# Pausing one batch's expert tiles while another batch's quaternion norms run

## The chip, the cores and the metric

The kernel runs on one core of one Trainium2 chip. The metric is the device time of one execution in microseconds (us); the number quoted for a kernel is the median of its runs. The engines are TensorE (PE, matrix products), VectorE (DVE), ScalarE (ACT, functions read from tables), GpSimd (POOL) and SyncE (SP, which starts DMA transfers).

## What is computed

Four sequences (batches 0 to 3) of 512 tokens with 128 features pass through four layers, each of the form `x = x + layernorm(layer(layernorm(x)))`:

```python
x = x + ln(causal_attention_with_relative_bias(ln(x)))      # 16 heads of 8
x = x + ln(gated_ffn(ln(x)))                                # hidden 384, silu
x = x + ln(quaternion_attention(ln(x)))                     # q, k normed, 16 heads
x = x + ln(mixture_of_experts(ln(x)))                       # 8 experts of 512, top 2

def quat_norm(q, eps=1e-6):                # the "quaternion norms"
    r, i, j, k = split(q, 4)
    n = sqrt(r*r + i*i + j*j + k*k + eps)
    return concatenate([r/n, i/n, j/n, k/n])
```

Everything is fp32.

## The kernel before

The four batches are worked on as a pipeline. Every layer is a generator on each engine, and one function, `plan` (inside `build_sandwich`), yields the order in which the generators of all engines are advanced. There are six **rounds** (r = 0 to 5) of 64 **half steps** each. In round r the first attention of batch r, the ffn of batch r-1 and the quaternion attention of batch r-2 advance together; in the last two rounds there is no first attention left. Each engine executes its own share of the plan strictly in that order, and semaphores alone tie the engines to each other. A call `put(r, first, stage, b, n, every)` places n pieces of a stage at half steps first, first+every, and so on of round r; a first half step above 63 falls in the next round. Within one half step TensorE takes its piece of the quaternion attention ("Q") first, then the other pieces in the order in which `put` was called; ScalarE and VectorE also take "Q" first there.

The stages that matter here, in rounds 4 and 5:

- **Q**, the quaternion attention: one 128x512 score product on TensorE (line 1783) and one exponential on ScalarE (line 966) per half step, 64 of them in a batch. Q of batch 2 fills round 4, Q of batch 3 fills round 5. Two PSUM banks take turns, so the product of a half step waits for the exponential of two half steps before. Every fourth half step TensorE also does `values` (line 1798, 8 products). At the end of each quarter VectorE copies the result out of PSUM (line 1052), TensorE turns it (line 1662) and VectorE divides it (lines 1220, 1221). The first `values` of batch 3 waits for the last division of batch 2.
- **F** of batch 3 in round 4: the ffn, whose last 12 pieces, at half steps 39 to 50, are the projections for quaternion attention and the **quaternion norms**. For the keys, then for the queries: projection (line 1752) on TensorE; Identity and Square (lines 944, 945) on ScalarE; a product that adds up the four parts (line 1756); Ln and Exp(-x/2) (lines 950, 952) on ScalarE; three operations on VectorE (1293, 1052, 1296). Identity of the queries waits for VectorE to be done with the keys. Its layernorm pieces on VectorE lie at half steps 32 to 35 (lines 1087 to 1118). By hand, one ScalarE table set that holds Ln and Exp is loaded ahead (line 938).
- **N** of batch 1: projection, layernorm, router and the ranking of tokens by expert; its last 15 pieces run from half step 59 of round 4 to half step 9 of round 5. The ranking is a product (lines 1830, 1832) and a long chain of small VectorE operations (lines 1373 to 1391).
- **X** of batch 0: the **expert tiles**. 15 tiles of 128 rows, a pipeline four pieces deep, so NX = 19 pieces. Piece j transposes tile j (line 1844), runs the up product of tile j-1 (bias 1856, products 1859) and the down product of tile j-3 (1871) on TensorE; ScalarE does the tanh of tile j-2 (999) and the square of tile j-1 (1015); VectorE does four operations (1052, 1415, 1423, 1431), of which 1423 waits for the down product of the same piece and 1431 for the square of the same piece; GpSimd copies the weights of an expert (743 to 752). The pieces after the fourteenth are partly empty: piece 15 has no transpose, 16 has only a down product, tanh and two VectorE operations, 17 only a down product and one VectorE operation, 18 only a store.

The tanh at line 999 is in a table set other than the one loaded at line 938. Where a function is not in the set at hand, the compiler has put a table load ahead of it.

Of the kernel before, what the change touches and what calls it, by code (L numbers as in the profile page):

```python
# [16 lines left out]
def build_sandwich(nc, X, Wq, bq, Wk, bk, Wv, bv, Wo, bo, rel_key, w_gate, w_up, w_down,  # L17
# [55 lines left out]
    NX = NT + 4  # L73

    def plan(quat_first=False):

        SL = 2 * NST
        other = [[] for _ in range((B + 2) * SL)]

        def put(r, first, stage, b, n, every=1):  # L80
            if 0 <= b < B:
                for k in range(n):
                    other[r * SL + first + k * every].append((stage, b))

        for r in range(B + 2):
            a, f, q = r, r - 1, r - 2
            late = 2 if q >= 1 else 0
            put(r, 0, "Q", q - 1, 5)
            if a < B:
                put(r, 2, "R", a, 1)  # L90
                put(r, 14, "R", a, 1)
                put(r, 30, "R", a, 1)
            put(r, 0, "A", a - 1, 6)
            put(r, 6, "N", q - 1, 2)
            if a < B:
                put(r, 6 + late, "F", f, 1)
                put(r, 7 + late, "F", f, 4, 2)
                put(r, 16 + late // 2, "F", f, 2)
                put(r, 18 + late, "F", f, 14)
                put(r, 32 + late, "F", f, 4, 2)  # L100
                put(r, 40 + late, "F", f, 12)
            else:
                put(r, 8, "F", f, 5)
                put(r, 16, "F", f, 20)
                put(r, 39, "F", f, 12)
            if a == 0:
                put(r, 1, "W", 0, 46)
            if a + 1 < B:
                put(r, 41, "H", a + 1, 2, 2)
                put(r, 47, "H", a + 1, 10)  # L110
                put(r, 52, "R", a + 1, 1)
            for slot in (54, 57, 60, SL - 1):
                put(r, slot, "S", f, 1)
            if q - 1 == 0:
                put(r, 54, "N", 0, 10)
                put(r + 1, 1, "N", 0, 10)
            if q - 1 == 1:
                put(r, 51, "N", 1, 5)
                put(r, 59, "N", 1, 15)
                put(r, 30, "X", 0, NX, 2)  # L120
            if q - 1 == 2:
                put(r, 10, "N", 2, 5)
                put(r, 18, "N", 2, 15)
                put(r, 17, "X", 1, NX, 2)
                put(r, 33, "C", 0, 4, 3)
                put(r, 50, "C", 0, 4)
        for stage in "HHIHHIHHRHHIHHHH":
            yield (stage, 0)
        for r in range(B + 2):
            a, q = r, r - 2  # L130
            if a < B:
                yield ("A", a)
            for s in range(SL):
                now = [("A", a)] if a < B else []
                quat = [("Q", q)] if 0 <= q < B else []
                yield from quat + now if quat_first else now + quat
                yield from other[r * SL + s]
        yield from [("Q", LAST)] * 5
        for k in range(RANKED):
            yield ("N", LAST)  # L140
            if 2 <= k <= 6 or k >= RANKED - 2:
                yield ("X", LAST - 1)
        for k in range(NE):
            yield ("D", LAST)
            yield from [("X", LAST - 1)] * (3, 3, 3, 3, 0, 0, 0, 0)[k]
            yield from [("C", LAST - 2)] * (2, 2, 2, 2, 0, 0, 0, 0)[k]
            yield from [("C", LAST - 1)] * (0, 0, 0, 0, 0, 4, 2, 2)[k]
        yield ("D", LAST)
# [10 lines left out]
    for stage, b in plan():  # L159
        piece = met.get((stage, b), 0)  # L160
        met[stage, b] = piece + 1
        if piece in FILLS.get(stage, ()) and not up_apart(stage, b, piece):
            fill_no[stage, b, piece] = len(fill_no)
        if piece in TURNS.get(stage, ()):
            turn_no[stage, b, piece] = len(turn_no)
            if stage == "N" and b < LAST:
                scattered_by[len(turn_no)] = b + 1
# [5 lines left out]
    def take(stages, quat_first=False):  # L173

        begun = {}
        for stage, b in plan(quat_first):
            if stage in stages:
                if (stage, b) not in begun:
                    begun[stage, b] = stages[stage](b)
                next(begun[stage, b], None)  # L180
# [1765 lines left out]
```

## Time and profile before

| | |
|---|---|
| runs | 846.36 us median of 3 (845.75 to 848.46) |
| profiled execution, first to last instruction | 843.3 us |
| TensorE busy | 86% of the span |
| ScalarE, VectorE, GpSimd busy | 60%, 49%, 21% |
| mean granted TensorE clock | 0.964 of full |

The profiled execution is known by its span, 843.3 us; the runs are 3.1 us longer than that by their median. Each row below begins with the start of an instruction or group in us from the first instruction, then its length, its engine, its source line, its operation, what it writes and reads, and in brackets the idle time ahead of it with the instruction that ended that time. Half step s of round 4 begins, as used below, with the exponential (line 966) of that number on ScalarE: half step 0 at 495.4, 42 at 566.88, 50 at 589.58, 60 at 612.73, and half step 0 of round 5 at 619.69, 6 at 629.77.

### The profile page before, as it was taken

The numbers are of one execution on the slowest core, as the hardware profiler recorded it, in microseconds if no ns is written. First come the engines' busy times: TensorE is split into PE (matmuls) and PEld (weight loads), VectorE is DVE, ScalarE is ACT, GpSimd is POOL, SyncE is SP. The second block draws the span as 40 slices with busy tenths as digits, with TensorE's granted clock in tenths as the row PEclk, the third lists the DMA queues.
The fourth block names the chain that finished last, engine by engine and source line by source line (L and its number), as shares of the span: only waits on it lengthen the run. The fifth ranks groups of instructions, "written<-read, shape, count | busy, mean of one in ns | idle before, by whom it ended". The sixth has DMA issues, their size and how long they took to land. (4 is left out here: it accounts for less than half of the span.)

```text
span 843.3 us, 21050 instructions
## 1 busy us (share of the span) xinstructions
PE 722.7 (86%) x8145; PEld 511.0 (61%) x8145; DVE 413.5 (49%) x1389; ACT 509.2 (60%) x1075; POOL 178.1 (21%) x307
## 2 busy tenths in 40 slices
PE   5789997989889999888999978887787878689994
PEld 3678875757645756665566753464553655467763
DVE  4355536483153464216353654564955646531326
ACT  3455565576567686866768855558554556555331
POOL 7101020000100000010100004322424484136130
PEclk9899999999899999999999997989989999989997
DMA  4610410001510100511001302000421121101010
GB/s 116 210 14 5 155 8 5 5 2 33 163 17 2 18 2 15 153 30 17 13 6 47 106 26 74 23 22 19 149 75 42 44 70 29 40 28 48 19 38 25
DMA packets 72358, 40.43 MB, mean 48 GB/s; under 512 B 42726, under 2 KB 62140, under 8 KB 72132
## 3 DMA queue, kind: packets, MB, share of 16 engines
q1 hardware_dynamic: 70468, 35.81, 15.5%
q0 software_dynamic: 1536, 3.15, 1.3%
q8 instruction: 65, 1.06, 0.5%
q14 instruction: 33, 0.27, 0.1%
q10 hardware_dynamic: 256, 0.13, 0.1%
HBM read 20.98 MB, written 17.96 MB: 46 GB/s over the span
## 5 line engine op out<-in xcount | busy, mean ns | idle before, releaser
L966 ACT ACTIVATE late<-ps,j_bias 128x512 f32<-128x512 f32 x256 | 173.4, 693 | 122.1 <-PE ps L1783 112.1
L1235 DVE TENSOR_REDUCE neg_max<-ps 128x2 f32<-128x32 f32 (+31 forms) x128 | 90.4, 707 | 164.7 <-PE ps L1627 160.7
L1783 PE MATMUL ps<-q_heads,k_parts 128*128 128x512 f32 x256 | 130.1, 527 | 20.2 <-ACT late L966 15.6
L806 ACT ACTIVATE probsT<-ps 128x128 f32<-128x128 f32 (+3 forms) x271 | 102.7, 428 | 71.9 <-PE ps L1642 49.6
L892 ACT ACTIVATE probs<-ps,neg_max 128x16 f32<-128x16 f32 (+31 forms) x256 | 110.0, 491 | 11.8 <-DVE neg_max L1235 11.2
L1642 PE MATMUL ps<-ident,probs 128*128 128x128 f32 x640 | 96.8, 281 | 8.3 <-ACT probs L892 8.3
L670 POOL TENSOR_TENSOR q_wide<-qT,eighth_mask 128x1024 f32<-128x1024 f32 x16 | 31.3, 1955 | 289.8 <-PE ps L1627 161.8
L1642 PEld LDWEIGHTS ps<-ident,probs 128*128 128x128 f32 x640 | 75.6, 143 | 21.5 <-ACT probs L892 10.7
L1783 PEld LDWEIGHTS ps<-q_heads,k_parts 128*128 128x128 f32 x256 | 47.9, 195 | 66.1 <-ACT late L966 39.4
L1798 PE MATMUL ps<-late,v_two 128*9 128x512 f32 x512 | 70.0, 620 | 9.6 <-DVE late L1221 7.4
L1620 PE MATMUL ps<-kT_two,q_wide 64*64 64x262 f32 (+16 forms) x1024 | 73.0, 350 | 3.8 <-DMA q_rel<-q_by_token 2.0
L1623 PE MATMUL ps<-toep,q_rel 64*64 64x262 f32 (+16 forms) x1024 | 70.3, 336 | 0.0
L743 POOL COPY probsT<-w1T 128x512 f32 x45 | 28.7, 638 | 139.7 <-DVE probsT L1423 76.4
L1859 PE MATMUL ps<-probsT 128*128 128x128 f32 x360 | 50.0, 284 | 2.5 <-ACT probsT L806 1.6
L1859 PEld LDWEIGHTS ps<-probsT 128*128 128x128 f32 x360 | 48.5, 200 | 4.5 <-ACT probsT L806 2.0
L1871 PE MATMUL ps<-probsT 128*128 128x128 f32 x360 | 49.4, 282 | 1.7 <-DVE probsT L1423 1.7
L1620 PEld LDWEIGHTS ps<-kT_two,q_wide 64*64 64x64 f32 x1024 | 32.3, 138 | 29.2 <-issue 21.4
L1871 PEld LDWEIGHTS ps<-probsT 128*128 128x128 f32 x360 | 45.5, 198 | 3.1 <-issue 3.0
L716 POOL DMA_INDIRECT x_by_expert<-xn,row_no x24 | 23.3, 972 | 109.6 <-DVE row_no L1386 103.5
L1627 PEld LDWEIGHTS ps<-ahead_mask,ahead_pick 64*64 64x64 f32 x1024 | 41.6, 139 | 7.4
L1623 PEld LDWEIGHTS ps<-toep,q_rel 64*64 64x64 f32 x1024 | 40.7, 139 | 8.1 <-issue 0.4
L1655 PE MATMUL ps<-probsT,v_two 128*9 128x128 f32 x1280 | 39.6, 280 | 0.0
(272 smaller groups left out, 1154.2 us busy)
## 6 DMA issues: line engine op xcount, KB each, us to landing
k_parts<-k_half SPq DMA_DIRECT2D x16, 256.0 KB, 3.0
q_parts<-q_half SPq DMA_DIRECT2D x16, 256.0 KB, 4.1
k_parts<-k_parts SPq DMA_DIRECT2D x16, 256.0 KB, 2.9
q_heads<-q_parts SPq DMA_DIRECT2D x64, 64.0 KB, 2.0
x_by_expert<-q_heads SPq DMA_DIRECT2D x3, 960.0 KB, 7.7
probsT<-x_by_expert SPq DMA_DIRECT2D x45, 64.0 KB
y_by_expert<-probsT SPq DMA_DIRECT2D x45, 64.0 KB
q_rel<-q_by_token SPq DMA_DIRECT2D x128, 8.0 KB, 2.4
```

Source lines behind the costliest of these rows:

```text
L806: return nc.scalar.activation(o, i, ACT.Copy)
L892: nc.scalar.activation(probs[:, k, 0:L], ps[:, k, 0:L], ACT.Exp, bias=neg_max[:, n % 4, o:o + 1]).then_inc(exp_ready.sem, 1)
L966: nc.scalar.activation(head_probs[:, i % SLOTS, :], ps[:, banks[i % len(banks)], :], ACT.Exp, bias=j_bias[:]).then_inc(e2_ready.sem, 1)
L1235: nc.vector.tensor_reduce(neg_max[:, n % 4, :], ps[:, k:k + OCT, 0:QS * (n + 1)], axis=AXX, op=ALU.max, negate=True).then_inc(max_ready.se ...
L1620: mm(bank[:, nears[z]:ends[z]], q_wide[rows, t % 2, blocks[z], :, :], kT[rows, nears[z]:ends[z]], start=(not nears[z]), stop=False, skip_g ...
L1623: mm(bank[:, nears[z]:ends[z]], q_rel[rows, t % 2, blocks[z], :, :], toep[rows, S - ends[z] + nears[z]:S], start=False, stop=False, skip_g ...
L1627: last = mm(bank[:, L - QS:L], ahead_pick[rows, z, :, :], ahead_mask[rows, :], start=False, stop=True, skip_group_check=True)
L1642: last = nc.tensor.transpose(ps[:, turned_bank(b, n, o), c * P:(c + 1) * P], probs[:, k, c * P:(c + 1) * P], ident[:])
L1783: mm(ps[:, banks[i % R], :], k_parts[:, hg, kc * P:(kc + 1) * P], q_heads[:, hg % 2, g, :], start=True, stop=True).then_inc(s2_ready.sem, 1)
L1798: last = mm(ps[32 * g:32 * g + D + 1, QV, :], v2_two[:, b % 2, kc, hg * GH + g, :], head_probs[:, (GH * j + g) % SLOTS, :], start=(kc == 0 ...
L1859: last = mm(ps[:, 1 + m % 2, k * P:(k + 1) * P], wc[:, m % 4, k * P:(k + 1) * P], xgT[:, m % 2, :], start=(b == BY_GELU), stop=True, skip_ ...
L1871: last = mm(ps[:, AM, 0:P], hb[:, n % 3, m * P:(m + 1) * P], wc[:, (b * NT + n) % 4, W1 + m * P:W1 + (m + 1) * P], start=(m == 0), stop=(m ...
```

## The change

In round 4 the 19 pieces of X of batch 0 stood on every second half step from 30: 30, 32, ... 62 and then 0 and 2 of round 5. Now six pieces stand on 29, 31, ... 39, none on 40 to 47, and the other thirteen on 48, 50, ... 62 and then 0, 2, 4, 6 and 8 of round 5. No operation is added, removed or altered by hand; where ScalarE's tables must be loaded follows from the new order.

```diff
--- before.py
+++ after.py
@@ -117,7 +117,8 @@
             if q - 1 == 1:
                 put(r, 51, "N", 1, 5)
                 put(r, 59, "N", 1, 15)
-                put(r, 30, "X", 0, NX, 2)
+                put(r, 29, "X", 0, 6, 2)
+                put(r, 48, "X", 0, NX - 6, 2)
             if q - 1 == 2:
                 put(r, 10, "N", 2, 5)
                 put(r, 18, "N", 2, 15)
```

## Rows read from the trace of the kernel before

**Rows 1.** The page, part 1: busy time, share of the span, instructions.

```profile
PE 722.7 (86%) x8145; PEld 511.0 (61%) x8145; DVE 413.5 (49%) x1389; ACT 509.2 (60%) x1075; POOL 178.1 (21%) x307
```

**Rows 2.** By stretch: length; PE, PEld, DVE, ACT, POOL busy (count); granted clock, DMA, GB/s.

```profile
566.88:589.58 22.70, 17.17 (x112) 11.86 (x111) 8.56 (x19) 20.22 (x30) 6.58 (x15) 1.00 0.08 21
589.58:612.73 23.15, 18.48 (x133) 14.43 (x134) 21.50 (x72) 12.92 (x23) 9.17 (x20) 1.00 0.50 152
612.73:619.69 6.96, 6.14 (x46) 4.51 (x45) 3.75 (x11) 4.79 (x10) 0.00 (x0) 1.00 0.16 49
619.69:629.77 10.08, 8.03 (x46) 4.10 (x47) 5.86 (x39) 4.02 (x6) 2.92 (x3) 0.83 0.26 73
```

**Rows 3.** ScalarE in order of time, 567 to 589: start, length, line, operation.

```profile
567.46 0.68 ACT L944 ACTIVATE hid<-ps,qbias_col 128x512 f32<-128x512 f32 x1
...
568.74 1.28 ACT L999 ACT_TABLE_LOAD   x1
...
572.32 1.28 ACT L950 ACT_TABLE_LOAD   x1
573.62 0.69 ACT L950 ACTIVATE hid<-ps,eps_col 128x512 f32<-128x512 f32 x1
...
580.74 0.69 ACT L944 ACTIVATE hid<-ps,qbias_col 128x512 f32<-128x512 f32 x1 [2.34 <-DVE k_half L1296]
...
587.48 0.63 ACT L952 ACTIVATE hid<-hid 128x512 f32<-128x512 f32 x1
```

**Rows 4.** VectorE in order of time, 576 to 593.

```profile
578.20 0.69 DVE L1293 SCALAR_TENSOR_TENSOR hid<-hid 128x512 f32<-128x512 f32 x1
...
579.67 0.98 DVE L1296 TENSOR_TENSOR k_half<-hid,k_half 128x512 fp32r<-128x512 f32 x1
```

**Rows 5.** ScalarE in order of time, 452 to 470, one round earlier.

```profile
452.03 0.72 ACT L944 ACTIVATE hid<-ps,qbias_col 128x512 f32<-128x512 f32 x1
...
468.39 0.63 ACT L952 ACTIVATE hid<-hid 128x512 f32<-128x512 f32 x1
```

**Rows 6.** TensorE in order of time, 566 to 590.

```profile
577.63 0.47 PE L1856 MATMUL ps<-b_pick,b_tile 128*128 128x512 f32 x1 [1.25 <-DVE probsT L1415]
577.93 1.05 PE L1859 MATMUL ps<-probsT 128*128 128x128 f32 x8
578.82 1.06 PE L1871 MATMUL ps<-probsT 128*128 128x128 f32 x8
...
582.06 1.12 PE L1756 MATMUL ps<-hid,same_part 128*128 128x512 f32 x2 [1.94 <-ACT hid L945]
```

**Rows 7.** VectorE in order of time, 538 to 562.

```profile
541.46 0.89 DVE L1087 BATCH_NORM_STATS2 stats<-ps 128x6 f32<-128x128 f32 x4 [0.56 <-PE ps L1739]
...
545.43 0.69 DVE L1431 SCALAR_TENSOR_TENSOR probsT<-probsT,ps 128x512 f32<-128x512 f32 x1 [2.29 <-ACT probsT L1015]
546.04 0.19 DVE L1098 TENSOR_SCALAR root<-y_moments 128x4 f32<-128x4 f32 x1
...
556.31 0.29 DVE L1221 TENSOR_TENSOR late<-ps,den 128x128 f32<-128x128 f32 x1
...
557.51 0.68 DVE L1431 SCALAR_TENSOR_TENSOR probsT<-probsT,ps 128x512 f32<-128x512 f32 x1
```

**Rows 8.** TensorE in order of time, 545 to 570.

```profile
557.38 1.37 PE L1798 MATMUL ps<-late,v_two 128*9 128x512 f32 x8
```

**Rows 9.** TensorE in order of time, 619 to 631.

```profile
622.33 0.39 PE L1830 MATMUL ps<-head_T 128*128 128x40 f32 x2
...
627.12 1.89 PE L1798 MATMUL ps<-late,v_two 128*9 128x512 f32 x8 [1.92 <-DVE late L1221]
```

**Rows 10.** VectorE in order of time, 619 to 631.

```profile
622.11 0.68 DVE L1052 COPY late<-ps 128x512 f32<-128x512 f32 x1
623.62 0.19 DVE L1373 TENSOR_TENSOR router<-ps,steps 128x32 f32<-128x32 f32 x1 [0.84 <-PE ps L1832]
...
626.68 0.29 DVE L1221 TENSOR_TENSOR late<-ps,den 128x128 f32<-128x128 f32 x1
```

## The prediction

> **What bounds the kernel now.** I began with the busy times of the page, to see which engine has the least room: TensorE, at 86% of the span [rows 1]. Moving tiles within the last rounds changes nothing about its work, so the change can win only idle time of TensorE, and lose by making new idle time. I then cut rounds 4 and 5 into the stretches that the change treats differently [rows 2]. From half step 42 to 50 (22.70 us) ScalarE is busy for 20.22 us, 89%, and TensorE for 17.17. From 50 to 60 of round 4 ScalarE has room (12.92 of 23.15) and VectorE is the fullest (21.50). In the first six half steps of round 5 (10.08 us) TensorE is busy for 8.03 at a mean granted clock of 0.83, VectorE for 5.86, ScalarE for 4.02. Last I read each stretch in order of time, for who waits for whom.
>
> In the norm stretch the reader should see ScalarE changing its tables again and again. Line 999, a tanh of a tile, loads a table at 568.74; the Ln that follows needs another at 572.32, the Exp behind it a third [rows 3]; Ln and Exp of the queries load once more each. That is five loads of 1.30 us between half steps 42 and 50 (572.32 to 573.62 [rows 3]). The up product of a tile meanwhile waits 1.25 us for a VectorE operation that is itself late for its tanh [rows 6].
>
> **Part 1, the norm stretch without tiles.** Tiles 6, 7 and 8 leave half steps 42, 44 and 46 (piece 5 only moves from 40 to 39, and piece 6 now stands at 48). With no tanh in between, the set loaded by hand serves all Ln, Exp and exponentials; one load is left, ahead of the tanh at 48. One round earlier, where no tile stands, the same norms show no load at all, and take 452.03 to 469.02, 17.0 us, with first-attention work on ScalarE between [rows 5]. Here they now take 567.46 to 588.11, 20.65 us [rows 3].
>
> The new length, step by step: Identity and Square 1.3 (567.46 to 568.74 [rows 3]); the summing product 1.1 [rows 6], then 0.4 for the next score product and 0.6 for the exponential ahead of Ln, 2.1; Ln and Exp 1.3 without loads; VectorE's three operations from 578.20 to 580.65, 2.45 [rows 4], with a handoff 2.6; then again 1.3, 2.1 and 1.3 for the queries. Sum 12.0 us. From the last Exp to the exponential of half step 50 it is 1.5 us now (588.11 to 589.58); it becomes one load, tanh, square and an exponential, some 3.4. So 20.65 + 1.5 = 22.1 becomes 15.4: **6.7 us saved**. The bounds: with the 17.0 us of the round before [rows 5] only 1.7 is saved; with all exponentials of Q hidden, and nothing but the eight steps of the norms in the way, 9.6 us of norms, 9.1.
>
> The Trainium skill (ScalarE: Activation LUTs, What ACT_TABLE_LOAD costs) puts a switch at 1283 ns for the load and some 1380 ns more for a drain. The trace has the 1.28 us and then the next function 0.02 later, and no drain ahead of the load either. By the page the load left at half step 48 would cost 1.4 more and the sum below would be that much higher; by the rows it does not, and I take the rows.
>
> **Part 2, the tiles on odd half steps, 29 to 39.** The number of tiles ahead of the norms stays six, but the order in VectorE's queue turns round. Now the first statistics of the layernorm (half step 32) start at 541.46, while the first tile waits for its weights, and only then VectorE waits for the tile's square until 545.43 [rows 7]. Piece 1 moves to 31, ahead of the statistics, so VectorE waits first: its 1.4 us of statistics (541.46 to 542.8) fall behind 546.04. Piece 2 gets ahead of the second layernorm step (1.3 us), and piece 3 ahead of Q's division at half step 36 (2.0 us, from 556.60 to 558.19 [rows 7]). That makes 4.7 us of VectorE work ahead of a division for which TensorE's `values` waits; they follow it at 557.38, 0.8 us after [rows 7, 8]. The root chain, stretched to 2.6 us by GpSimd's copies now, is shorter by 0.9 when it comes later, and 0.8 is slack; some more hides in waits for the tiles' own products. From there the order of TensorE's work is the same. I take **2.1 us lost**, between 0 (VectorE's waits absorb it) and 4.7.
>
> **Part 3, what is moved to the end.** A full tile is 2.4 us of TensorE (577.63 to 579.88 and a transpose [rows 6]). Half steps 48 to 58 keep a full tile each and cost the same. At half step 62 piece 13 is full where 16 was nearly empty: an up product of 1.36 and a square of 0.6 more, of which the wait ahead of the new round hides about half; **0.9 lost** by half step 0 of round 5. There piece 14 stands instead of 17: VectorE's three further operations hold back the ranking product, now at 622.33 [rows 9], by **1.7**. Behind it stands piece 15, up and down, **2.3** on TensorE, where there was nothing.
>
> Now VectorE's order decides. It takes the operations of piece 15 ahead of Q's copy at half step 2 and the ranking chain at 3, and piece 16 ahead of the division at 4. Of piece 15's operations two have to wait for TensorE's products of the same piece (0.3 + 0.7). So what VectorE does after TensorE has finished half step 2 is today 623.62 to 626.97, 3.35 us [rows 10]; it becomes 1.0, the copy of 0.7 that is hidden now (622.11 [rows 10]), the chain of 3.35 and 1.0 for piece 16, 6.0 in all, **2.7 more**. `values` of batch 3 waits for that: it waits 1.92 us today [rows 9], and will wait about 3. Last, piece 17 puts a down product of **0.9** at half step 6. Sum: 0.9 + 1.7 + 2.3 + 2.7 + 0.9 = **8.5 us lost**. The bounds: if TensorE's work alone counts, it is 7.1 us more (three tiles of 2.4) less the 1.9 of idle time and about 0.5 at half step 62, and 2.5 less if the low clock that follows the wait is avoided (`values` takes 1.89 us there, 1.37 in part at low clock at 557.38 [rows 8, 9]), so 2.2; if piece 17 also falls into the low clock, 9.4.
>
> GpSimd's weight copies move with the tiles; they run ahead by up to four tiles, and the pause lets them. SP's loads and stores of rows and its sends of batch 3's norms keep their order from half step 48 on, and the scatter of batch 1 follows the ranking chain as before: its price is in the sum. Nothing later in round 5 is free of what is late at half step 6, as Q, N and X there follow in order, and the tail is one chain.
>
> **Sum.** 2.1 - 6.7 + 8.5 = +3.9 us on a span of 843.3, 847.2. The runs lie 3.1 above the span, and the forecast is 846.4 + 3.9 = **850.3 us**. A measurement of this kernel can tell about 0.3% (2.5 us) from no change.
>
> **The rivals.**
> - *It evens out* (no change). TensorE's work is conserved and each tile costs its 2.4 us wherever it stands; the odd half steps cost nothing, and VectorE's longer queue hides beside TensorE's longer one: 0 - 6.7 + 7.1 = +0.4, 846.8. For it speaks that both halves are near TensorE's price of a tile. Against it, VectorE's in-order queue behind piece 15, which today already ends last there.
> - *ScalarE was the bound, and the next round has room* (faster). Four loads of 1.30 fewer and three tiles of 1.2 us of ScalarE less in a stretch where it is 89% busy; in round 5 the tiles fill TensorE's wait of 1.92 us and keep its clock up. -6.7 + 2.2 with the odd half steps free: -4.5, 841.9. It decides if VectorE's division at half step 4 comes before TensorE is through with piece 16. The Trainium skill (Perfetto Trace Analysis, Identifying the Most-Contended Engine) says to relieve the engine with the highest occupancy within a regime first, and by that rule this is the outcome. Against it: the relief moves the work to a place where another engine ends last.
> - *The clock falls in the norm stretch* (slower still). Without tiles TensorE has some 10 us of work in 15 there, and waits 2.5 us in one piece for the keys. At 557.38 and 627.12 products that followed such waits ran at the lower of the two clocks, 1.2 GHz instead of 2.4 [rows 8, 9]. The summing product, the first tile after the pause and `values` at half speed give +3: 853.3. Against it, the clock stayed at 1.00 through the waits of 1.94 and 1.25 us of the stretch today [rows 2, 6].
>
> **Chances.** The forecast 0.50, the clock rival 0.12, evening out 0.24, faster 0.14. So slower by over 0.3% 0.62, within it 0.24, faster 0.14. The forecast's own range is 848.9 to 853. The whole range goes from 844.0, which takes in evening out and a part of the way to the faster case, to 855.0, the clock rival with a piece 17 at low clock; it leaves out most of the faster case and little above.
>
> **What would show it.** Right: one table load where there were five, norms of some 12 us from the first Identity to the last Exp, half step 42 some 2 us late, half step 50 some 4.6 us early and half step 6 of round 5 3 us or more late, with `values` of batch 3 waiting for the division (line 1221) for 2.5 us or more. Wrong: norms over 15 us; half step 42 on time; or `values` waiting under 1 us, as then VectorE is not behind, and the faster case is near. It would also be wrong if the order of small waits in half steps 50 to 60, which I take as unchanged, came out otherwise.

## The result and the profile after

The changed kernel takes **850.17 us**, the median of 17 runs (846.15 to 855.71), against 845.75 for the kernel before in as many; the ratio is **1.0048, interval 1.0032 to 1.0064**. It is slower by 0.5%, as forecast (850.3). That the two times differ by only 0.1 us is luck: the forecast added 3.9 us to 846.4, the median of three runs, and the 17 runs of before have a median 0.6 lower. The measured step is 4.1 us by the ratio and 4.4 by the medians.

The profiled execution is the slowest of the 17: 853.5 us from first to last instruction, 10.2 over the profile of before. So the two profiles can't be compared by their ends. I compare by **offsets**: the time of an event counted from the end of the ffn's down products in round 4 (541.42 before, 541.69 after), less the same before. A plus is later. An event is meant by its start, a division by its end. Single profiles differ in offset by up to 1 us ahead of the norms without any edit there: at the Identity of the keys it is -0.8 and -1.0 in two profiles below (the pause with even half steps; the exponential in place of the tanh) whose order up to there is that of before.

The page's busy times, as [rows 1]:

```profile
PE 731.1 (86%) x8145; PEld 518.1 (61%) x8145; DVE 414.8 (49%) x1389; ACT 504.4 (59%) x1071; POOL 177.6 (21%) x307
```

The same four stretches as [rows 2], with the same half steps at their ends: 42 to 50 and 50 to 60 of round 4, 60 to the start of round 5, and its half steps 0 to 6.

```profile
570.90:586.45 15.55, 11.92 (x57) 5.97 (x58) 3.02 (x7) 12.11 (x19) 0.00 (x0) 0.89 0.02 5
586.45:609.42 22.97, 19.58 (x134) 15.69 (x135) 21.32 (x72) 12.81 (x22) 9.18 (x20) 0.93 0.52 160
609.42:617.75 8.33, 7.51 (x58) 5.90 (x58) 5.17 (x15) 5.48 (x11) 4.23 (x9) 1.00 0.14 44
617.75:633.18 15.43, 11.69 (x81) 8.11 (x80) 9.52 (x46) 6.79 (x12) 4.44 (x8) 0.94 0.21 60
```

The norm stretch is 15.55 us where it was 22.70, and ScalarE in it is busy for 12.11 of that, 78% instead of 89. Half steps 0 to 6 of round 5 are 15.43 where they were 10.08. TensorE is busy there for 11.69 us instead of 8.03 and idle for 3.7 instead of 2.1: more work, and more waiting as well.

ScalarE in the norm stretch, answering [rows 3]:

```profile
571.48 0.68 ACT L945 ACTIVATE hid<-ps,qbias_col 128x512 f32<-128x512 f32 x1
...
575.56 0.68 ACT L951 ACTIVATE hid<-ps,eps_col 128x512 f32<-128x512 f32 x1
...
578.91 0.69 ACT L945 ACTIVATE hid<-ps,qbias_col 128x512 f32<-128x512 f32 x1
...
582.93 0.63 ACT L953 ACTIVATE hid<-hid 128x512 f32<-128x512 f32 x1
583.58 1.28 ACT L1000 ACT_TABLE_LOAD   x1
```

From the first Identity to the last Exp it is 12.07 us instead of 20.65, and the only table load behind the first Identity is the one ahead of the first tanh after the norms.

VectorE and then TensorE ahead of it, answering [rows 7] and [rows 8]:

```profile
545.81 0.69 DVE L1432 SCALAR_TENSOR_TENSOR probsT<-probsT,ps 128x512 f32<-128x512 f32 x1 [3.69 <-ACT probsT L1016]
546.41 0.89 DVE L1088 BATCH_NORM_STATS2 stats<-ps 128x6 f32<-128x128 f32 x4
...
559.28 0.29 DVE L1222 TENSOR_TENSOR late<-ps,den 128x128 f32<-128x128 f32 x1
```

```profile
559.72 1.90 PE L1799 MATMUL ps<-late,v_two 128*9 128x512 f32 x8 [2.66 <-DVE late L1222]
```

The statistics (line 1088 here) now begin only when line 1432 has had the tile's square, at 546.41 instead of 541.46; the division ends at 559.57, offset +2.7, and `values` waits 2.66 us for it, starts at offset +2.1 and then runs at the lower clock, 1.90 us (granted clock 0.50 from 559.72 to 561.62).

TensorE and VectorE at the start of round 5, answering [rows 9] and [rows 10]:

```profile
621.73 0.39 PE L1831 MATMUL ps<-head_T 128*128 128x40 f32 x2 [0.25 <-DVE head_T L1366]
...
624.04 1.06 PE L1872 MATMUL ps<-probsT 128*128 128x128 f32 x8
...
630.84 1.58 PE L1799 MATMUL ps<-late,v_two 128*9 128x512 f32 x8 [2.15 <-DVE late L1222]
...
632.94 1.87 PE L1872 MATMUL ps<-probsT 128*128 128x128 f32 x8
```

```profile
625.14 0.29 DVE L1424 SCALAR_TENSOR_TENSOR probsT<-probsT,ps 128x128 f32<-128x128 f32 x1 [1.70 <-PE ps L1872]
625.35 0.68 DVE L1432 SCALAR_TENSOR_TENSOR probsT<-probsT,ps 128x512 f32<-128x512 f32 x1
625.94 0.68 DVE L1053 COPY late<-ps 128x512 f32<-128x512 f32 x1
626.54 0.18 DVE L1374 TENSOR_TENSOR router<-ps,steps 128x32 f32<-128x32 f32 x1
...
630.40 0.29 DVE L1222 TENSOR_TENSOR late<-ps,den 128x128 f32<-128x128 f32 x1
```

These rows show the queue: line 1424 waits for the down product of piece 15 (624.04 to 625.10), then come 1432 and the copy that used to be hidden, and only then the ranking chain, which TensorE's product had made ready at 622.98. The chain starts 3.5 us later behind the ranking product than before: 2.1 of it until the down product of piece 15 ends, 1.4 in the VectorE operations behind that. The division then follows the start of the chain after 4.15 us instead of 3.35, with the two operations of piece 16 between. `values` waits 2.15 us for the division.

The offsets, with those of a second profile of the same kernel (label e1_after_again) beside my sum:

| event | forecast | after | again |
|---|---|---|---|
| Identity of the keys | +2.1 | +3.8 | +4.8 |
| division at half step 52, past the norms | -4.6 | -3.4 | -3.2 |
| ranking product, round 5 | -2.0 | -0.9 | -0.5 |
| division at half step 4, round 5 | +3.0 | +3.5 | +3.9 |
| batch 2's normed rows (line 1119) | +3.9 | +2.4 | +3.6 |

### The profile page after: what moved, and what is told of

It reads as the page before. It is cut to its first block and busy times, and to the rows that moved or that the text cites. A ratio compares the mean times of both kernels' runs of the same rounds, so it can differ in the third digit from the quotient of the medians.

```text
span 853.5 us, 21046 instructions
## 1 busy us (share of the span) xinstructions
PE 731.1 (86%) x8145; PEld 518.1 (61%) x8145; DVE 414.8 (49%) x1389; ACT 504.4 (59%) x1071; POOL 177.6 (21%) x307
## 5 line engine op out<-in xcount | busy, mean ns | idle before, releaser
L893 ACT ACTIVATE probs<-ps,neg_max 128x16 f32<-128x16 f32 (+31 forms) x256 | 110.0, 491 | 13.7 <-DVE neg_max L1236 13.1
L1860 PE MATMUL ps<-probsT 128*128 128x128 f32 x360 | 54.4, 301 | 2.4 <-ACT probsT L807 1.6
L1860 PEld LDWEIGHTS ps<-probsT 128*128 128x128 f32 x360 | 53.4, 218 | 4.7 <-ACT probsT L807 2.0
L1872 PE MATMUL ps<-probsT 128*128 128x128 f32 x360 | 51.7, 291 | 1.5 <-DVE probsT L1424 1.5
L1872 PEld LDWEIGHTS ps<-probsT 128*128 128x128 f32 x360 | 48.3, 208 | 2.8 <-issue 2.7
```

The source lines that it names most:

```text
L893: nc.scalar.activation(probs[:, k, 0:L], ps[:, k, 0:L], ACT.Exp, bias=neg_max[:, n % 4, o:o + 1]).then_inc(exp_ready.sem, 1)
L1860: last = mm(ps[:, 1 + m % 2, k * P:(k + 1) * P], wc[:, m % 4, k * P:(k + 1) * P], xgT[:, m % 2, :], start=(b == BY_GELU), stop=True, skip_ ...
L1872: last = mm(ps[:, AM, 0:P], hb[:, n % 3, m * P:(m + 1) * P], wc[:, (b * NT + n) % 4, W1 + m * P:W1 + (m + 1) * P], start=(m == 0), stop=(m ...
```

## The experiments

Each was timed in turns with the kernel before on the same chip; a ratio stands with its interval. They are in the order in which they ran. The diffs are shortened; in those of "Pieces 15 to 18 later" and "VectorE alone on even half steps" a minus is a line of the changed kernel, in the others a line of the kernel before.

**The changed kernel again.** 

> The changed kernel once more, for a second profile. My sum (lead-in of the odd half steps +2.1, norms -6.7, end of round 4 and start of round 5 +8.5) expects 3 to 5 us over the kernel before. The profile shown with the result ran 10 us longer than that of the kernel before, most of it after half step 6 of round 5; if that part belongs to the change, this profile shows it again, if it is the spread of single executions, it is gone and round 5 from half step 16 on is within 2 us of before.

850.46 us; 1.0061 (1.0039 to 1.0082). Its profile is 848.6 us long. The offsets of the table agree with the first profile within 1.2 us. From the normed rows of batch 2 to the end it is 197.3 us, in the first profile 205.9, before 198.3. So the extra 7.6 us there are not in every execution of this kernel; they are the spread of single executions, as the second theory had it.

**The odd half steps alone.** 

> Pieces 0 to 5 on half steps 29 to 39, the others where they were before (42 to 66): the lead-in alone. My sum expects +2.1 us (the profile of the changed kernel had half step 41 late by 3.3), that is 847.5 to 849.5. The rival in which VectorE's waits absorb the turned-round order expects no change.

```diff
-                put(r, 30, "X", 0, NX, 2)
+                put(r, 29, "X", 0, 6, 2)
+                put(r, 42, "X", 0, NX - 6, 2)
```

851.59 us; 1.0063 (1.0040 to 1.0086): about 5 us, over my figure. In its profile the offset is +2.7 at the division of half step 36 and +3.8 at the Identity of the keys, and is 3.8 or 3.9 at every later event of the table. `values` after the division, the row that answers [rows 8]:

```profile
561.06 1.46 PE L1799 MATMUL ps<-late,v_two 128*9 128x512 f32 x8 [2.67 <-DVE late L1222]
```

So moving six pieces by one half step costs as much as the whole change did. The rival in which it costs nothing is out.

**The pause with even half steps.** 

> Pieces 0 to 5 on 30 to 40 as before, the pause from 41 to 47, the others as in the changed kernel: the change without the odd half steps. My sum expects the changed kernel less 2.1 to 3.3 us, about 1 to 2 over before, with the same 12 us of norms and the same late division in round 5. If the odd half steps cost nothing this is as slow as the changed kernel; if round 5 had room for the tiles it is some 4 us faster than before.

```diff
-                put(r, 30, "X", 0, NX, 2)
+                put(r, 30, "X", 0, 6, 2)
+                put(r, 48, "X", 0, NX - 6, 2)
```

845.30 us; 1.0005 (0.9974 to 1.0036), the same as before as far as this timing can tell. ScalarE's first Identity and last Exp:

```profile
570.86 0.68 ACT L945 ACTIVATE hid<-ps,qbias_col 128x512 f32<-128x512 f32 x1
...
581.51 0.63 ACT L953 ACTIVATE hid<-hid 128x512 f32<-128x512 f32 x1
```

The norms take 11.3 us. Offsets: 0.0 at the division of half step 36, -8.8 past the norms, -6.2 at the ranking product, -1.9 at the division of round 5, -2.1 at the normed rows. Between the Identity of the keys and the division past the norms the pause gives 8.0 us, and up to the division of round 5 6.9 are lost again: the pause by itself is nearly even, and the odd half steps made the loss.

**Pieces 15 to 18 later.** 

> The changed kernel with pieces 15 to 18 on half steps 5, 7, 9 and 11 of round 5 instead of 2, 4, 6 and 8, behind the division for which values of batch 3 waits. If VectorE's in-order queue is what costs (my sum), the ranking chain and the division no longer have the operations of pieces 15 and 16 ahead of them: values waits 2 us or less and the kernel is 2 to 3 us faster than the changed one. If only TensorE's work counts, it is the same as the changed one.

```diff
-                put(r, 48, "X", 0, NX - 6, 2)
+                put(r, 48, "X", 0, 9, 2)
+                put(r + 1, 5, "X", 0, NX - 15, 2)
```

846.28 us; 1.0011 (0.9987 to 1.0035), 4 us faster than the changed kernel. VectorE's copy, the first of the ranking chain and the division, then `values` on TensorE:

```profile
623.01 0.69 DVE L1054 COPY late<-ps 128x512 f32<-128x512 f32 x1
624.53 0.19 DVE L1375 TENSOR_TENSOR router<-ps,steps 128x32 f32<-128x32 f32 x1 [0.83 <-PE ps L1834]
...
627.59 0.29 DVE L1223 TENSOR_TENSOR late<-ps,den 128x128 f32<-128x128 f32 x1
```

```profile
628.03 1.90 PE L1800 MATMUL ps<-late,v_two 128*9 128x512 f32 x8 [1.92 <-DVE late L1223]
```

The copy is hidden again, the wait is 1.92 us as in [rows 9], and from ranking product to division nothing is lost (offset -0.4 at both; +4.3 between them in the changed kernel). The tiles' TensorE work behind it fits in: offset -0.1 at the normed rows. The theory that only TensorE's work counts is out, as that work is the same. The edit takes TensorE's products of pieces 15 and 16 out of the way together with VectorE's operations, so how the 4.3 us divide between the two is read from the rows of the changed kernel above (2.1 and 2.2) and was not tried by itself.

**No table loads, tiles in place.** 

> The kernel before, with the tiles where they were, but the last batch's norms use a tanh in place of the Ln and do without the table set loaded by hand (so that part of the result is left out of this kernel): no table load at all between half steps 41 and 50. It asks how much of the gain in the norm stretch is table loads and how much is the tiles. Six loads of 1.3 us go. If ScalarE bounds the stretch, the norms are 5 to 6.5 us shorter (14 to 15.5 instead of 20.65) and the kernel 5 to 7 us faster; if TensorE's tile work bounds it (17 us of work in 22.7), 3 us or less.

```diff
-                nc.scalar.preload_act_table_set("natural_log_exp_and_others")
+                if b < LAST:
+                    nc.scalar.preload_act_table_set("natural_log_exp_and_others")
...
-                    nc.scalar.activation(lin_sq, bank7, ACT.Ln, bias=eps_col[:])
+                    nc.scalar.activation(lin_sq, bank7, ACT.Ln if b < LAST else ACT.Tanh, bias=eps_col[:])
```

838.48 us; 0.9915 (0.9893 to 0.9938), 7 us faster.

```profile
567.27 0.68 ACT L945 ACTIVATE hid<-ps,qbias_col 128x512 f32<-128x512 f32 x1
...
576.56 0.69 ACT L945 ACTIVATE hid<-ps,qbias_col 128x512 f32<-128x512 f32 x1 [1.12 <-DVE k_half L1297]
...
580.60 0.63 ACT L953 ACTIVATE hid<-hid 128x512 f32<-128x512 f32 x1
```

The norms take 14.0 us with all tiles among them. Without loads 6.7 us go; without tiles as well (11.3) another 2.7. ScalarE bound the stretch, and most of what the pause won was table loads. This kernel leaves the right values of batch 3's norms out: it says what the loads cost, not how to be rid of them.

**An early start, with and without the pause.** 

> Tiles from half step 24 on every second half step to 40, pause 41 to 47, the rest from 48, so that the last pieces stand on 62, 0 and 2 as before; the separate ffn product of the last batch uses another PSUM bank for it. Nothing runs on into round 5. By the measured terms the norms give -8, round 5 costs nothing, and three full tiles now share half steps 24 to 40 with the ffn: 7.1 us of TensorE work less some 4 us of its idle time, +3 to +5. So 841 to 844. If the tiles ahead of the layernorm hold back VectorE as the odd half steps did, the gain is gone.

> Tiles from half step 24 on every second half step without a pause: the early start alone, with the same other PSUM bank. Half steps 42 to 50 keep three full tiles and the table loads. If each tile costs TensorE's 2.4 us wherever it stands, this only moves them and is the same as before; if the last tiles of round 4 and the first half steps of round 5 are dear (VectorE's queue), it is 2 to 4 us faster.

```diff
-    UP_APART = 1
+    UP_APART = 4
...
-                put(r, 30, "X", 0, NX, 2)
+                put(r, 24, "X", 0, 9, 2)        # e7_early_only: put(r, 24, "X", 0, NX, 2)
+                put(r, 48, "X", 0, NX - 9, 2)
```

849.76 us, 1.0040 (1.0016 to 1.0064), with the pause; 854.66, 1.0104 (1.0079 to 1.0129), without. Both expectations missed. After the ffn's down products of round 4 the pause does what it should (-7.7 past the norms, -7.1 at the normed rows), but these end at 550.17 and 552.94 instead of 541.42, that is, 9.7 and 11.3 us later when counted from half step 0 of round 4; of that, some 7.1 are the work of the three tiles, at 2.4 a tile. TensorE of the one without a pause:

```profile
536.68 0.30 PE L1844 MATMUL ps<-ident,probsT 128*128 128x128 f32 x1 [1.25 <-DVE probsT L1052]
539.05 0.76 PE L1856 MATMUL ps<-b_pick,b_tile 128*128 128x512 f32 x1 [2.07 <-POOL probsT L752]
...
542.17 1.91 PE L1730 MATMUL ps<-xnT,wuT 128*128 128x512 f32 x2
```

The pipeline's start makes TensorE wait 1.25 us for the first copy and 2.07 us for the first weights. Then it runs at the lower clock, the ffn's two up products in 1.91 us (granted clock 0.50) instead of 1.02, in a stretch where TensorE has no room: before, it is busy there for 10.9 us of 10.9 (530.50 to 541.42). The wait for the first weights is there before too, but at half step 32, behind the ffn's down products:

```profile
543.41 0.47 PE L1856 MATMUL ps<-b_pick,b_tile 128*128 128x512 f32 x1 [1.64 <-POOL probsT L752]
```

Both kernels also give the ffn product another PSUM bank; its share was not tried by itself.

**Both repairs.** 

> The pause with the first six pieces on even half steps and pieces 15 to 18 on half steps 5, 7, 9 and 11 of round 5: both repairs in one. The even half steps were worth about 5 us and the late last pieces about 4 against the changed kernel. If they are independent, this is 841 to 842, 0.5% faster than before; if they overlap, about 845.

```diff
-                put(r, 30, "X", 0, NX, 2)
+                put(r, 30, "X", 0, 6, 2)
+                put(r, 48, "X", 0, 9, 2)
+                put(r + 1, 5, "X", 0, NX - 15, 2)
```

841.37 us; 0.9969 (0.9944 to 0.9994). That is 3.9 us under before by the medians and 2.6 by the ratio; a third of its runs lie over 3 us above their median. Offsets: -6.7 past the norms, -4.1 at the ranking product and at the division.

**An exponential in place of the tanh, tiles in place.** 

> The kernel before with every tile where it was, but the three tiles whose tanh falls among the norms take an exponential there, which is in the norms' table set, and VectorE makes the gate of it (add and halve, reciprocal, multiply: two operations more a tile, some 1.4 us each): same mathematics, one table load where there were five. If the loads are what the norm stretch lost, this keeps most of the 7 us that the kernel without loads gained: 5 us faster than before, 840 to 841. If VectorE's longer way for three tiles becomes the bound, 2 us or less.

```diff
+                        by_exp = b == 0 and n in (4, 5, 6)
-                                             ACT.Tanh, scale=GELU_C * GELU_S)
+                                             ACT.Exp if by_exp else ACT.Tanh,
+                                             scale=GELU_C * GELU_S * (-2.0 if by_exp else 1.0))
...
+                            step(nc.vector.tensor_scalar(hv, hv, 1.0, 0.5, ALU.add, ALU.mult))
+                            step(nc.vector.reciprocal(hv, hv))
+                            nc.vector.tensor_tensor(out=hb, in0=hv, in1=ps, op=ALU.mult)
```

(`hv`, `hb` and `ps` stand here without their indices.) 854.90 us; 1.0116 (1.0083 to 1.0148), where 840 to 841 was expected. VectorE's three operations for one tile:

```profile
566.41 0.43 DVE L1419 TENSOR_SCALAR probsT<-probsT 128x512 f32<-128x512 f32 x1 [1.99 <-ACT probsT L1001]
566.88 3.35 DVE L1421 RECIPROCAL probsT<-probsT 128x512 f32<-128x512 f32 x1
570.26 0.69 DVE L1422 TENSOR_TENSOR probsT<-probsT,ps 128x512 f32<-128x512 f32 x1
```

The reciprocal of 128x512 takes 3.35 us, where I had taken it for an operation like its neighbours, 0.7. The loads are gone from the norms, but TensorE's next up product has to wait for the last of the three:

```profile
571.10 0.76 PE L1866 MATMUL ps<-b_pick,b_tile 128*128 128x512 f32 x1 [3.56 <-DVE probsT L1422]
```

The norms take 20.3 us.

**VectorE alone on even half steps.** 

> The changed kernel, but VectorE alone takes the first six pieces on 30 to 40 while TensorE, ScalarE, GpSimd and SP take them on 29 to 39. If the cost of the odd half steps is the order in VectorE's queue (my step), the division at half step 36 and the projection of the keys are back to within 1 us of before and the kernel is about as fast as the one with the pause on even half steps, 845 to 847. If it is TensorE's order, nothing comes back: 850.

```diff
-                put(r, 29, "X", 0, 6, 2)
+                put(r, first, "X", 0, 6, 2)     # first = 30 for VectorE, 29 for the others
```

846.77 us; 1.0025 (1.0002 to 1.0048), 3.4 us under the changed kernel. The Identity of the keys is at +1.0 instead of +3.8, the division of half step 36 at +1.1, and `values` follows the work ahead of it without a wait:

```profile
560.38 1.05 PE L1799 MATMUL ps<-late,v_two 128*9 128x512 f32 x8
```

TensorE has the changed kernel's order there. So about three quarters of the lead-in's cost is the order in VectorE's queue.

**Without the table set loaded by hand.** 

> The kernel before without the table set loaded by hand ahead of the last batch's norms; nothing is moved. With tiles in between, that load is undone by the next tanh, so two of the six loads from half step 41 on go (the hand's own and the tanh's), and Ln and Exp keep their four. By the 1.1 us that each of the six loads was worth in the kernel without any, 2 to 2.6 us faster than before, 842.5 to 843.5; if only the loads on the way from Ln to VectorE count, no change.

```diff
-                nc.scalar.preload_act_table_set("natural_log_exp_and_others")
+                if b < LAST:
+                    nc.scalar.preload_act_table_set("natural_log_exp_and_others")
```

846.85 us; 1.0009 (0.9991 to 1.0027): no change that the timing can tell, and not the 2 to 2.6 us that I gave first. In its profile the offset past the norms is -2.3:

```profile
568.77 0.64 ACT L1000 ACTIVATE probsT<-probsT 128x512 f32<-128x512 f32 x1
...
571.21 1.28 ACT L951 ACT_TABLE_LOAD   x1
...
573.21 1.28 ACT L953 ACT_TABLE_LOAD   x1
...
586.36 0.63 ACT L953 ACTIVATE hid<-hid 128x512 f32<-128x512 f32 x1
```

The tanh at 568.77 needs no load, Ln and Exp still do. Of the 2.3 us only 1.3 are in the norms, from the Identity of the keys to the division, and that is one load: four stand there instead of five. The other 1.0 is ahead of the Identity, where the profiles of the pause with even half steps and of the exponential show -0.8 and -1.0 with the hand's load in place, so it need not be the edit. Why the 1.3 do not reach the median is open; the interval ends at 0.8 us of gain, with a spread of 6.6 us of single executions.

**Both repairs again.** 

> The kernel with even half steps, the pause and late last pieces once more, beside the one without the hand's load: its first interval against before (0.9944 to 0.9994) only just left 1. If both repairs are additive as the profiles say (division at half step 4 of round 5 at -4.1), it is 3.5 to 4.5 us faster than before again.

842.14 us; 0.9969 (0.9940 to 0.9997), the same ratio as the first time, with offsets of -4.3 at the ranking product and the division. It beats the kernel before by 0.3%, or 2.6 us by the ratio, less than the 3.5 to 4.5 that I expected and the profile shows (4.1 us between the medians), and the changed one by 7 to 8 us.

## Why the prediction was right, step by step

The direction, the time and the main mechanism (a norm stretch relieved, VectorE's queue late twice) came out. Of the five groups of terms below four were mis-sized, and that the sum fits is in part luck: the lead-in cost at least 1.7 us more than I had, the norms gained up to 1.2 more, VectorE's queue cost 0.7 less and piece 17 some 1 to 2 less.

- **Norm stretch, -6.7.** The norms' length was right to 0.7 (12.0; 12.07 in the first profile, and 11.3 in the four in which the clock held at 1.00: the changed kernel again, even half steps, later pieces, VectorE alone). Up to the division of half step 52 the measured gain is 7.9 in those four. In the four other profiles with the pause the granted clock was 0.89 from half step 42 to 50, and the gain is 7.2 (the first), 7.8 (the early start) and twice 6.8 (both repairs). What I took for the catch-up after the last Exp was 0.5 too dear.
- **Odd half steps, +2.1.** Right place, too small: +3.8 in two profiles, +4.8 and +5.0 in two more, and about 5 us by time. Up to `values` the term is right: it starts 2.1 late in all four profiles. The rest comes behind it, at the lower clock after a wait of 2.7 to 4.3 us, which I had left out of this term: `values` takes up to 1.90 instead of 1.37, and the next tile, from its transpose to the score product behind it, 2.75 us (561.54 to 564.29) instead of 2.04 (559.01 to 561.05), and 3.76 in the second profile. Two steps of my working up to `values` were weak all the same: the operations put at 2.0 us take 1.6 by the times beside them (556.60 to 558.19), and after the 0.9 and the 0.8 I took off another 0.9 for which I had no row. That 2.1 came out is luck to that extent.
- **End of round 4 and piece 14, +2.6.** Measured +2.5 to +2.7 in the seven profiles that have both.
- **Piece 15 and VectorE's queue, 2.3 + 2.7.** Measured +4.3 (2.1 + 2.2 by the rows above), and 0 when the pieces stand behind the division.
- **Piece 17, +0.9.** It does not add: -1.0 and -0.3 from the division to the normed rows. Its down product is there (632.94, 1.87 us long at the lower clock). A part of what hides it is the clock: `values` ahead of it took 1.89 us before, 1.58 in the first profile and 1.04 in the second. I priced the product and left the clock as it was. That the clock is all of it isn't shown.
- **The signs I named.** One load instead of five is there. Half step 6 of round 5, to be 3 us late or more, was 3.1 late in the first profile and 2.7 in the second. Half step 42 was 3.8 late (4.8 in the second) and not 2, half step 50 was 3.4 early (3.2) and not 4.6, and `values` of batch 3 waits 2.15 us, under the 2.5 that I asked for: VectorE's way from the ranking product to the division was 0.7 shorter than I had it.

Of the rivals, "it evens out" describes the pause by itself (1.0005), not the change. The faster case had the right bound for the norm stretch: ScalarE was the fullest engine there (89%), and relieving it in place gained 7 us. So far the trace agrees with the rule of the Trainium skill (Perfetto Trace Analysis, Identifying the Most-Contended Engine) to optimize the engine with the highest occupancy first. What the faster case missed is the place where the work went. The clock rival came in small, but not rarely: the norms without tiles ran at 0.89 in four of eight profiles, and there took 0.1 to 1.1 us more than the 11.3 of the others (11.4, 12.1, 12.4, 12.4), not 3. On the table load the rows stand: 1.28 us in all profiles here, and the next function 0.02 later wherever it had nothing else to wait for. The drain of some 1380 ns that the Trainium skill (ScalarE: Activation LUTs, What ACT_TABLE_LOAD costs) adds to a switch does not show, and the measurement decides. Five loads fewer between the first Identity and the last Exp made this way 6.7 us shorter, 1.3 each.

**Open:** three of the fourteen profiles take 204 to 206 us from batch 2's normed rows to the end, the others 197 to 199. In two of the three the granted clock is low for 13.7 us at about 650, in the third for three shorter times. The changed kernel shows both kinds. What decides between them was not tried. The runs hint that an edit can make long executions likelier: 5, 4 and 4 of 12 runs lie over 3 us above their median in the three timings with the pause and even half steps (alone, and with late pieces twice), and 9 of the 108 of the kernel before. It is part of the spread of single runs, and the timed differences (5 us for the changed kernel in its second timing) need not match the offsets (3.6) more closely than that.

## What to carry to other kernels

A queue in order turns a shift by one place into the wait of whatever now stands ahead: before moving a piece, read for each engine which operation it gets ahead of, and what the moved piece itself waits for; here one half step cost 5 us, and eight half steps of pause nothing. Where two kinds of work share ScalarE, count the table loads that their interleaving makes before pricing the work itself; most of the gain was there (6.7 of 9.4 us of the norms' length). No kernel here got that gain with right values and the tiles in place. Work pushed past a boundary should land behind what the next stage is waiting for, not ahead of it.

## What the runs showed of the hardware

- VectorE's reciprocal of 128x512 takes 3.35 us, its multiplication of the same shape 0.69, its two-step scalar operation 0.43. The division by a reciprocal of 128x16 that this kernel does elsewhere takes 0.25 and hides this.
- Where Ln and Exp follow each other and the compiler places the loads, it loads once for each (571.21 and 573.21 above), though one set with both exists and is used when it is loaded by hand.
